# Respreading projection, maxima, rows and output stage over the steps of a graph-attention kernel

## The diff under test

The projection halves of the next head go from steps 0 and 1 to 0 and 3, and the copies of each half are cut in two pieces, in steps 1, 2 and 4, 5. The maxima of the next head move from steps 3 to 17 to steps 7 to 21, that is into the head itself; head 0 does those of 5 tiles in the prologue and of 3 within itself. The prologue takes the resident tiles as 7th to 11th, so that eleven tiles have buffers of their own, and its first adjacency load no longer waits for the transposes. The last head's rows come every second step, as in the other heads. The output stage runs for 16 steps from step 11 in another order of tiles, within the loop; its first five tiles use one PSUM buffer alone while the last eight row halves use the other; VectorE takes the subtraction of GpSimd, ScalarE the copies of steps 16 and later. The aggregation's groups go in a new order.

```diff
-LAST_ROW_STEPS = (0, 1, 3, 4, 6, 7, 9, 10)
+FIRST_COLS = 5
-OUT_ORDER = (0, 1, 2, 3, 8, 9, 10, 11, 4, 5, 6, 7, 12, 13, 14, 15)
-GROUPS = (0, 2, 1, 3)
+OUT_ORDER = (8, 9, 10, 11, 0, 1, 2, 3, 12, 13, 14, 15, 4, 5, 6, 7)
+GROUPS = (2, 0, 3, 1)
+OUT_ALONE = 5
 def row_step(...):
-    return steps * h + (2 * i if h < heads - 1 else LAST_ROW_STEPS[i])
+    return steps * h + 2 * i
 def max_step(h, c, steps):
-    return steps * (h - 1) + 3 + 2 * c
+    return steps * (h - 1) + 7 + 2 * c
 def aux_order(heads, steps, rows, cols):
...
-            if h >= 1:
+            if h >= 1 or c >= FIRST_COLS:
                 at[max_step(h, c, steps)] += [("max", h, 2 * c + half) for half in range(2)]
...
         at[steps * (h - 1)].append(("proj", h, 0))
-        at[steps * (h - 1) + 1].append(("proj", h, 1))
-        at[steps * (h - 1) + 6].append(("value", h, 0))
-        at[steps * (h - 1) + 11].append(("crow", h, 0))
-        at[steps * h + 3].append(("crow", h, 1))
+        at[steps * (h - 1) + 3].append(("proj", h, 1))
+        at[steps * (h - 1) + 10].append(("value", h, 0))
+        at[steps * (h - 1) + 14].append(("crow", h, 0))
+    for h in range(heads):
+        at[steps * h + 6].append(("crow", h, 1))
...
-    TILES = [NR + c for c in range(NCT)] + STREAMED + RESIDENT
+    STORED = [NR + c for c in range(NCT)] + STREAMED
+    TILES = STORED[0:6] + RESIDENT + STORED[6:]
...
+    def out_buf(k):
+        return 1 if k < OUT_ALONE else (k + OUT_ALONE) % 2
...
 # SP, prologue
-                elif j == 0:
-                    sp.wait_ge(tr_done, KT)
                 sp.dma_start(rows_in(j), adj_rows[TILES[j]]).then_inc(rows_loaded[j % NA], 16)
-                if NA <= j < NS + NA:
-                    store_mask(j - NA)
+                if j >= 8:
+                    store_mask(j - 8)
+            for m in range(NT - 8, NS):
+                store_mask(m)
 # SP, in each step
-                    for n in loads_at(g):
-                        load_mask(n)
                     for r in rows_at(g, TO_TURN_LO):
                         turn_low(r)
                     for r in rows_at(g, TO_TURN_HI):
                         turn_high(r)
+                    for n in loads_at(g):
+                        load_mask(n)
 # ACT, prologue
-            RAW = ((2,), (3,), (4, 5), (6,), (7, 8), (9, 10), (11, 12), (13, 14, 15))
+            RAW = (range(2, 11), (11,), (12,), (13,), (14,), (15,), (), ())
 # ACT, last head
+                    if s >= ST and out_index(s) is not None:
+                        keep_heads_T(out_index(s))
 # POOL, last head
-                    k = out_index(s + 1)
-                    if h == H - 1 and k is not None:
-                        pool.wait_ge(o_hi_ready, k + 1)
-                        g_.tensor_tensor(o_parts(k)[:, HK:HK + OLD], kept(k), o_parts(k)[:, 0:OLD], ALU.subtract)
...
 # DVE: the six copies, now a function called in four steps
+            def pack(h, i, second):
...
+                if not second:
...
                     v.tensor_copy(kA(par)[0:64, cols], split_hi[64:128, :])
                     v.tensor_copy(kA(par)[64:128, cols], split_hi[64:128, :])
                     v.tensor_copy(qA(par)[0:64, cols], split_hi[0:64, :])
+                else:
                     v.tensor_copy(qA(par)[64:128, cols], split_lo[0:64, :])
                     v.tensor_copy(qB(par)[0:64, cols], split_hi[0:64, :])
                     v.tensor_copy(kB(par)[0:64, cols], split_lo[64:128, :]).then_inc(packs_ready, 1)
+            PACK_AT = {1: (0, False), 2: (0, True), 4: (1, False), 5: (1, True)}
...
                     for one in jobs[2:]:
                         drain(*one)
+                    if not last and s in PACK_AT:
+                        pack(h + 1, *PACK_AT[s])
 # PE: aux buffers, and the groups of the aggregation
-                ps = aux_ps[n % 2]
+                ps = aux_ps[n % 2 if n < ALONE else 0]      # ALONE: row half 8 of the last head
+                if n >= ALONE:
+                    pe.wait_ge(aux_done, n)
...
+            IN_LOOP = {21: (0, 0), 22: (1, 0), 25: (0, 1), 26: (1, 1)}
...
             for q in range(2):
-                first_blocks(q, 3)
+                group_into(q, 2)
+            for group in range(3):
+                group_into(2, group)
+            for q in range(3):
+                group_into(q, 3)
...
+            transform(0)
+            for group in range(4):
+                group_into(3, group)
+            for q in range(1, NB):
+                transform(q)
```

More of the change, by code:

```diff
@@ L9, with row_step @@
 STREAMED_ROWS = (2, 5, 7)
-LAST_ROW_STEPS = (0, 1, 3, 4, 6, 7, 9, 10)
+FIRST_COLS = 5
 TO_EXP, TO_HI, TO_LOW, TO_TURN_HI, TO_TURN_LO, TO_WEIGH, TO_KEEP = 1, 2, 3, 3, 4, 6, 7
 OUT_STEP = 11
-OUT_ORDER = (0, 1, 2, 3, 8, 9, 10, 11, 4, 5, 6, 7, 12, 13, 14, 15)
-GROUPS = (0, 2, 1, 3)
+OUT_ORDER = (8, 9, 10, 11, 0, 1, 2, 3, 12, 13, 14, 15, 4, 5, 6, 7)
+GROUPS = (2, 0, 3, 1)
+OUT_ALONE = 5
 AGG_ORDER = (2, 3, 0, 1)
-def row_step(h, i, heads, steps):
-    return steps * h + (2 * i if h < heads - 1 else LAST_ROW_STEPS[i])
+def row_step(h, i, steps):
+    return steps * h + 2 * i
 def max_step(h, c, steps):
-    return steps * (h - 1) + 3 + 2 * c
+    return steps * (h - 1) + 7 + 2 * c
 def aux_order(heads, steps, rows, cols):
@@ L35, in aux_order @@
         for c in range(cols):
-            if h >= 1:
+            if h >= 1 or c >= FIRST_COLS:
                 at[max_step(h, c, steps)] += [("max", h, 2 * c + half) for half in range(2)]
         for i in range(rows):
-            at[row_step(h, i, heads, steps)] += [("row", h, 2 * i + half) for half in range(2)]
+            at[row_step(h, i, steps)] += [("row", h, 2 * i + half) for half in range(2)]
     for h in range(1, heads):
         at[steps * (h - 1)].append(("proj", h, 0))
-        at[steps * (h - 1) + 1].append(("proj", h, 1))
-        at[steps * (h - 1) + 6].append(("value", h, 0))
-        at[steps * (h - 1) + 11].append(("crow", h, 0))
-        at[steps * h + 3].append(("crow", h, 1))
+        at[steps * (h - 1) + 3].append(("proj", h, 1))
[3 more added lines that the diff above has]
+        at[steps * h + 6].append(("crow", h, 1))
     return at
@@ L82, in adj_preln_kernel @@
     RESIDENT = [t for t in range(NR) if t not in STREAMED_ROWS]
-    TILES = [NR + c for c in range(NCT)] + STREAMED + RESIDENT
-    NS = NCT + len(STREAMED)
+    STORED = [NR + c for c in range(NCT)] + STREAMED
+    TILES = STORED[0:6] + RESIDENT + STORED[6:]
+    AT = {t: j for j, t in enumerate(TILES)}
+    NS = len(STORED)
     JOBS_AT = aux_order(H, ST, NR, NCT)
     FIRST = [("proj", 0, 0), ("proj", 0, 1), ("value", 0, 0)]
-    FIRST_MAX = [[("max", 0, 2 * c + half) for half in range(2)] for c in range(NCT)]
+    FIRST_MAX = [[("max", 0, 2 * c + half) for half in range(2)] if c < FIRST_COLS else [] for c in range(NCT)]
     FIRST_MAX[4].append(("crow", 0, 0))
-    FIRST_MAX[7].append(("crow", 0, 1))
     JOB = {job: n for n, job in enumerate(FIRST + [job for jobs in FIRST_MAX + JOBS_AT for job in jobs])}
@@ L94, in job @@
         return JOB[(kind, h, i)]
-    ROW_STEP = [row_step(h, i, H, ST) for h in range(H) for i in range(NR)]
+    ALONE = JOB[("row", H - 1, NR)]
+    ROW_STEP = [row_step(h, i, ST) for h in range(H) for i in range(NR)]
     RT = NR * H
@@ L101, in rows_at @@
         return [r for r in range(RT) if ROW_STEP[r] + stage == g]
-    USES = sorted([(row_step(h, t, H, ST), "row", h, t) for h in range(H) for t in STREAMED]
-                  + [(max_step(h, c, ST), "max", h, c) for h in range(1, H) for c in range(NCT)])
+    USES = sorted([(row_step(h, t, ST), "row", h, t) for h in range(H) for t in STREAMED]
+                  + [(max_step(h, c, ST), "max", h, c) for h in range(H) for c in range(NCT)
+                     if h >= 1 or c >= FIRST_COLS])
     USE = {use[1:]: n for n, use in enumerate(USES)}
@@ L109, in loads_at, with before_out @@
         return [n for n in range(2, len(USES)) if USES[n - 2][0] + 1 == g]
-    LAST_STEPS = ST + 8
+    LAST_STEPS = OUT_STEP + NT + 1
     def out_index(s):
[L115 to L119, removed]
+        return s - OUT_STEP if OUT_STEP <= s < OUT_STEP + NT else None
+    def out_buf(k):
+        return 1 if k < OUT_ALONE else (k + OUT_ALONE) % 2
+    def before_out(k):
+        return k - 1 if k < OUT_ALONE else None if k == OUT_ALONE else max(k - 2, OUT_ALONE - 1)
+    RESTORE = {9: [(2, 0), (2, 1)], 10: [(2, 2), (2, 3)], 17: [(3, 0), (3, 1)], 19: [(3, 2), (3, 3)]}
     def pool_step(s):
@@ L219, in mask_row, with mask_buf @@
         def mask_row(n): return masks[:, len(RESIDENT) + n % 2, :]
[L221 to L225, removed]
+        def mask_buf(t):
+            if t in RESIDENT:
+                return masks[:, RESIDENT.index(t), :]
+            m = STORED.index(t)
+            return mask_packs[:, m % NM, :] if m % NM < 4 else mask_row(m % NM)
         def masks_stored(eng):
@@ L280, in adj_preln_kernel, with aux_buf, aux_flat, ot_ps @@
```

(209 more changed lines are left out.)

49 lines of the change are left out of this document (19 added, 30 removed).

## What the kernel has to compute

```python
def _L0_gnn_ref(node_matrix, adjacency_matrix, Wks, Wqs, Wvs, Wo):     # 8 heads of 64, 2048 nodes
    adj = jnp.maximum(adjacency_matrix, eye)
    q = jnp.einsum('nd,hdk->hnk', node_matrix, Wqs)
    k = jnp.einsum('nd,hdk->hnk', node_matrix, Wks)
    v = jnp.einsum('nd,hdk->hnk', node_matrix, Wvs)
    scores = jnp.einsum('hqk,hmk->hqm', q, k) * kd ** (-0.5)
    scores = scores + IDENTITY_BIAS * eye - MASK_VAL * (1.0 - adj)
    att = jax.nn.softmax(scores, axis=-1)
    return jnp.einsum('hqm,hmk,hko->qo', att, v, Wo)

def _L1_gnn_ref(x, adj, W, b):
    deg = adj.sum(axis=1)
    dis = (deg + EPS) ** (-0.5)
    a_norm = dis[:, None] * adj * dis[None, :]
    return (a_norm @ x) @ W.T + b

h = jnp.maximum(_layernorm(x, axis=-1), 0.0)          # x 2048x256, adj 2048x2048, float32
x = x + _L0_gnn_ref(h, adj, L0_gnn_Wks, L0_gnn_Wqs, L0_gnn_Wvs, L0_gnn_Wo)
h = jnp.maximum(_layernorm(x, axis=-1), 0.0)
x = x + _L1_gnn_ref(h, adj, L1_gnn_W, L1_gnn_b)
```

## Where the time went without the edit

| what | us |
|---|---|
| median of 3 runs | 990.82 (990.48 to 998.28) |
| the profiled execution, and its span | 994.35, 991.9 |
| busy: PE, DVE, ACT, POOL | 792.0, 686.9, 579.7, 454.0 |
| heads start, by the first projection matmul on the chain | 97.0, 176.1, 266.8, 357.4, 447.6, 536.5, 628.5 |
| the chain of waits: PE, DVE, DMA | 59%, 19%, 7% of the span |
| mean granted TensorE clock | 0.892 |

### One profiled run, no edit

One profiled execution on the slowest core, in us unless ns is written; L12 is line 12 of the kernel. 1 busy time (PEld: TensorE's weight loads), 2 busy tenths in 40 slices (PEclk: granted clock), 3 DMA queues, 4 the chain that ended last, 5 costly groups with the idle time before them and its releaser, 6 DMA issues.

```text
span 991.9 us, 22658 instructions
## 1 busy us (share of the span) xinstructions
PE 792.0 (80%) x9572; PEld 490.6 (49%) x9572; DVE 686.9 (69%) x1294; ACT 579.7 (58%) x546; POOL 454.0 (46%) x237
## 2 busy tenths in 40 slices
PE   2655899789969978997998799789967465548798
PEld 2332466455636645663665366356634343434455
DVE  7884877778887878877788878888864254535522
ACT  5375689468837965894697379558966452122210
POOL 1001477356735754674667357546755455122100
PEclk9786899889979988999899799889988777858899
DMA  8798499579938975996799389759996647440001
GB/s 237 274 350 326 87 180 235 112 156 174 216 75 172 210 151 131 181 224 117 159 194 189 82 177 205 147 122 214 225 215 119 149 68 160 90 81 1 1 22 63
DMA packets 330180, 156.00 MB, mean 157 GB/s; under 512 B 308192, under 2 KB 315232, under 8 KB 328032
## 3 DMA queue, kind: packets, MB, share of 16 engines
q1 hardware_dynamic: 330080, 154.57, 71.3%
HBM read 69.07 MB, written 14.16 MB: 84 GB/s over the span
## 4 chain that ended last, share of the span: by engine, by line
PE 59%; DVE 19%; DMA 7%; issue 5%; ACT 4%; POOL 3%; SPq 2%; DVEq 0%; ACTq 0%; POOLq 0%
PE aux_ps L1091 5%; PE aux_ps L1118 5%; PE aux_ps L1122 5%; PE scores_ps L1188 4%; PE aux_ps L1108 4%; DMA work<-work 4%; PE scores_ps L1190 4%; PE scores_ps L1189 4%; DMA work<-in_adj_dram 3%; PE aux_ps L1267 3%; PE acc_ps L1160 2%; PE acc_ps L1215 2%; PE aux_ps L1259 2%; PE acc_ps L1158 2%; PE acc_ps L1159 2%
## 5 line engine op out<-in xcount | busy, mean ns | idle before, releaser
L524 POOL TENSOR_TENSOR work<-work 128x1024 f16<-128x1024 f32 x128 | 279.8, 2205 | 74.0 <-DMA work<-work 66.9
L627 ACT ACTIVATE work<-scores_ps 128x1024 f32<-128x1024 f32 x128 | 130.2, 1017 | 237.0 <-PE scores_ps L1190 207.5
L542 POOL TENSOR_TENSOR work<-work 128x1024 f16<-128x1024 f32 x64 | 143.3, 2240 | 240.9 <-ACT work L631 240.9
L826 DVE CUSTOM_DVE_ANT_0 work<-aux_ps,masks 128x1024 f32<-128x1024 f32 x128 | 156.1, 1220 | 89.7 <-POOL work L524 55.2
L809 DVE CUSTOM_DVE_ANT_0 junk<-aux_ps,masks 128x1024 bf16<-128x1024 f32 x116 | 141.3, 1219 | 30.8 <-PE aux_ps L1108 30.4
L631 ACT ACTIVATE work<-work 128x1024 f16<-128x1024 f32 x128 | 135.3, 1057 | 11.6
L1211 PE MATMUL acc_ps<-values,work 128*128 128x65 f16 x1024 | 125.5, 197 | 15.0 <-DVE work L1002 8.0
L584 ACT ACTIVATE work<-work,row_shift 128x2048 f32<-128x2048 f32 x64 | 127.2, 1987 | 0.3 <-DVE row_shift L831 0.3
L1215 PE MATMUL acc_ps<-values,work 128*128 128x65 f16 x1024 | 125.8, 199 | 0.0
L1213 PE MATMUL acc_ps<-values,work 128*128 128x64 f16 x1024 | 125.1, 197 | 0.0
L1211 PEld LDWEIGHTS acc_ps<-values,work 128*128 128x128 f16 x1024 | 100.4, 101 | 50.0 <-DVE work L1002 13.4
(11 more groups left out here) (169 smaller groups left out, 1484.4 us busy)
## 6 DMA issues: line engine op xcount, KB each, us to landing
masks<-mask_rows SPq DMA_DIRECT2D x80, 512.0 KB, 4.3
work<-in_adj_dram SPq DMA_DIRECT2D x16, 1024.0 KB, 10.4
mask_rows<-packs SPq DMA_DIRECT2D x8, 512.0 KB, 7.8
mask_rows<-masks SPq DMA_DIRECT2D x8, 512.0 KB, 8.8
heads_kept<-head_out SPq DMA_DIRECT2D x28, 128.0 KB, 2.9
work<-work SPq DMA_TRANSPOSE x192, 4.9
work<-in_x_dram SPq DMA_DIRECT2D x4, 512.0 KB, 5.4
packs<-in_x_dram SPq DMA_DIRECT2D x1, 2048.0 KB, 10.3
```

Of the source, the lines that this page charges most:

```text
L524: g_.tensor_tensor(row_lo_sb[:, cols], row_prob(r)[:, cols], row_hi_sb(r)[:, cols], ALU.subtract).then_inc(row_lo, 1)
L542: g_.tensor_tensor(prob_lo(n), prob(s), prob_hi(n), ALU.subtract).then_inc(lo_pool, 1)
L826: v.tensor_tensor_reduce(out=row_prob(r)[:, cols], in0=aux_flat(n), in1=mask_rows("row", h, t)[:, cols], scale=1.0, scalar=-3e38, op0=ALU. ...
```

## On the chip

The edit saved 3.1% of the run time.

The changed kernel took 961.48 us (median of 4, 957.9 to 967.99) against 992.66 for the kernel before (median of 4); the ratio is 0.9685, with a 95% interval of 0.961 to 0.976. That is faster by 31 us, where 114 were forecast, and outside the forecast range.

What follows compares the result with a forecast made beforehand. It took TensorE to carry most of a middle head's chain, with a stretch at the head's start held by the projection halves and VectorE's copies; savings of 50 + 8 + 56 = 114 left 877 us; predicted 880, 848 to 925 in 8 of 10.

Steps and rivals of the forecast that it cites:

- seven heads: Seven heads, projection halves spread over six steps: some 7 us saved in each, 50 us in all.
- prologue: Prologue: eleven tiles taken in without waiting for a buffer and three tiles of maxima dropped should give 8 us.
- last head, output stage, end: From the last head to the kernel's end: 216 us instead of 272, a saving of 56.
- Middle heads, 84 us each: A middle head of 92 us falls to about 84 when its projection halves are spread over six steps.
- a floor of 80: Middle head: with VectorE at 73.6 us, TensorE 81.5, DMA about 76, spreading can't bring it far under 80.
- eleven steps at 4.9: Last head: rows every second step end the hold by transposing DMAs; eleven steps come to 54 us.
- Output steps: Output stage: about 6 us each for transposes, 2.58 of projection and copies; sixteen and one more step make 102.
- What is left behind the loop: After the loop: twelve groups of the aggregation, 13.81 us per four, and the transforms, about 60 us.
- The other side, 1020 us: Slower case: DMA queue keeps heads at 90, last head's eleven steps 115, output steps 7.9; about 1020; chance of slower 0.05.

## Afterwards

### Why the prediction was right about the direction and wrong about the size

The kernel got faster by 31 us, as forecast in direction; 114 were forecast. The main cause of the gain is the spacing of the last head's rows: with only that put back to the old steps, in the changed kernel, the time was 987.71 us, the same as before the change (ratio 0.9991, 0.9958 to 1.0023). The prologue gained as well, but the seven heads lost about as much. The main reason that the gain is not 41 us more: VectorE's copies of the projection into `packs` collide with GpSimd's subtractions; with all six copies of a half made together, in steps 1 and 5, the kernel took 920.15 us, which is inside the forecast range.

By the profiled executions, forecast and measured change of each part:

```
                                  forecast   measured
seven heads                         -50       +13   (head 0 +9.5, heads 1 to 6 +3.7)
prologue                             -8       -14.5
last head, output stage, end        -56       -34.5
sum                                -114       -35.7
```

**Middle heads, 84 us each: the step that failed.** The prediction took VectorE's 73.6 us of work in a head as fixed and let the two projection halves spread over six steps without new waits. The work is not fixed. A copy of 64x1024 fp16 elements takes 0.42 us when GpSimd is idle, and up to 2.27 when GpSimd subtracts (2.36 in the kernel before). In the kernel before, all six copies of a half stood together, and only one or two ran into a subtraction; cut in two, the pieces in steps 2 and 4 fall just on them. All copies of the run went from 67.6 to 98.9 us. In steps 3 and 5 the maxima, VectorE's drains of the PSUM buffers that TensorE needs next, stand behind them. TensorE waits for the one of step 3 (5.7 us in each of heads 1 to 6) and then runs the second projection half in 4.1 to 5.3 us, where the first half took 2.75; in head 4 the granted clock is 0.52 meanwhile. So the long step (in head 4, 12.9 us in step 1 of the kernel before) is back in step 3, at 14.4. With all six copies of a half in steps 1 and 5 the copies of the run took 51.8 us, that wait was 0.41, and heads 1 to 6 fell from 91.3 to 84.2 us each, which is the forecast size. That it agrees so closely is partly luck: the 84 was a judgement above a floor of 80, not a sum. So spreading was sound and its price was mis-sized: it depends on what GpSimd does at that moment.

The Trainium skill has the mechanism: its page "SBUF — State Buffer", section "Who interferes with whom", says that VectorE in a two-port mode and GpSimd share a pair of SBUF ports, and that whoever issues first has it for the whole instruction while the other "**fully blocks** (not throttle)". The trace agrees: blocked copies lasted 2.25 us, GpSimd's subtractions about 2.2; in which mode the copies ran, the trace does not show. The same section of the Trainium skill says that a VectorE instruction with at most one SBUF input, outside those modes, does not contend with GpSimd. The trace agrees on that too: the 256 drains of PSUM with one SBUF operand took 1.21 to 1.23 us, beside GpSimd or not.

**Head 0: a term that was missing.** Three tiles of maxima went from the prologue into head 0, and the prediction counted only what the prologue would gain. With them put back head 0 took 75.8 us in place of 87.2, and the kernel 953.66; the prologue did not get measurably longer. By the medians they cost about 8 us in all, though the intervals of the two ratios overlap a little. In the trace they stand behind the slow copies, as in the other heads. With the copies moved and the maxima left in place head 0 still took 84.4 us (with 8.8 us of copies in place of 13.4), so shorter copies alone took off 2.8. How the loss is shared between the drains and the copies is open.

**Prologue: right, and too small.** The forecast was 8 us from freely flowing loads and fewer maxima. It was 14.5, and 11.4 of it (95.9 to 84.5 us until the first exponential) is there with all maxima in the prologue; so most came from the other changes there, to the loads, the stores and their order. Which of these did more was not tried.

**Last head: right in its mechanism.** The prediction said that closely set rows bind the last head to the transposing DMAs and that a row every second step frees it: eleven steps at 4.9, or 54 us. They took 59.9. With the rows close, VectorE waited 35.1 us for GpSimd, which waited 40.6 for DMAs, and the head's fifteen intervals took 127.5 us; with them spread, VectorE waited for GpSimd not at all, and they took 94.6. Two of the steps were long because VectorE waited 3.6 and 6.9 us for streamed masks, which the change now loads behind the transposing DMAs of a step; that was read from the trace and not tried.

**Output steps: mis-sized.** 17 of them were put at 6 us, 102; from step 11 of the last head to the end of the loop (776.6 to 898.3) they took 121.7. In that stretch the granted clock was 0.86. Six casts of VectorE and one subtraction, 0.2 to 0.4 us elsewhere in the stretch, took 1.8 to 2.4 beside an instruction of GpSimd, as the copies did: 12.9 us more in all, and all seven lie on the chain of waits. No run takes them away, so how much of the 20 us they have, and how much the clock, is open. What is left behind the loop was put at 60 and took 57.9.

**The other side, 1020 us,** assumed that the DMA queue paces the heads at 90 us. They did stay at 91, but not for that reason: with the copies out of the way and the same transfers, they ran at 84. It also put an output step at 7.9 us and the last head's eleven steps at 115; they took 7.2 (121.7 for 17) and 59.9.

### What to carry to other kernels

The busy time of a VectorE copy is not a constant that can be moved about: before you move SBUF-to-SBUF copies into another step, look at what GpSimd does in that step, and price each copy that meets a GpSimd instruction at that instruction's length. Then look at what stands behind it on VectorE: here the slow copies cost about 7 us a head where TensorE waited for a drain behind them (91.3 against 84.2 us), and no step became long in head 0 once no such drains stood there. A pipeline through several engines and transposing DMAs can have a shortest spacing: here rows issued closer than every second step gave waits, and giving the last head the spacing of the others was worth 26 us (987.71 against 961.48), while all the rest of the change came to nothing net.

### What the runs showed of the hardware that was not expected

- Consecutive VectorE copies did not slip in together when GpSimd ended an instruction: while GpSimd had a next subtraction ready, each copy was held for about one of them (2.25 and 2.25 us for two copies beside two subtractions that took 4.57). So the loss grew with the number of subtractions that the copies met: the six copies of steps 2 and 4 of head 4 took 10.9 us together, where six at 0.42 are 2.5. Of all 96 copies 42 were held in the changed kernel, 16 in the kernel before, and 8 with the copies in steps 1 and 5.
- It goes both ways: GpSimd's subtraction of 128x1024 elements took 2.13 us in most places, and 3.27 in one place in each of heads 1 to 6, where VectorE's own subtraction of two SBUF tensors, 1.21 us, started beside it.
- A wait of TensorE was paid twice: after 5.73 us of idle time the twelve matmuls of a projection half took 5.23 us, at a granted clock of 0.52; with the copies moved, after a wait of 0.41 us, they took 2.76, and the granted clock of the whole stretch was 1.00 in place of 0.76. The last wait alone does not decide it: in head 0 of that run the twelve took 4.10 us after a wait of 0.31, behind several shorter waits.
